# Who issues what in an edge pass: indices copied on GpSimd, SyncE's loads and stores spread over the pairs of a group

## The chip, the cores and the metric

The program runs on one core of one Trainium2 chip. The metric is the device time of one execution in microseconds (us), from the first to the last thing the core does; lower is better. Times given for a comparison are medians over several executions. TensorE (PE) does matmuls and transposes, VectorE (DVE) and ScalarE (ACT) elementwise work, GpSimd (POOL) elementwise work and indirect DMAs (gathers), and SyncE (SP) issues plain DMAs only. Each engine runs its own instruction stream in order; they meet through semaphores.

## The reference

A two-layer graph transformer with residual, then a mixture of experts, on 3125 nodes of 256 features and 50000 edges sorted by destination. For each layer:

```python
q = (x @ Wq + bq).reshape(n, H, C)          # n = 3125, H = 4, C = 64
k = (x @ Wk + bk).reshape(n, H, C)
v = (x @ Wv + bv).reshape(n, H, C)
e = (edge_attr @ We).reshape(-1, H, C)      # edge_attr: 50000 x 194
kj = k[src] + e
vj = v[src] + e
logits = einsum('ehc,ehc->eh', q[dst], kj) / sqrt(C)
m = segment_max(logits, dst)
ex = exp(logits - m[dst])
denom = segment_sum(ex, dst)
a = ex / (denom[dst] + 1e-16)
agg = segment_sum(vj * a[:, :, None], dst)
return agg.reshape(n, H * C) + x @ Ws + bs
```

The first layer reads the layernorm of x, the second the relu of the first; x plus the second is then put through a top-2-of-8 gated expert network.

## The kernel before, in words

The program is a row of stages: node products of layer 1 (`node_blocks`, "first"), the edge pass of layer 1, a chain pass that joins partial sums, the node products of layer 2 ("middle"), the edge pass of layer 2, a chain pass, the last node blocks and the experts. The change touches the two edge passes (`edge_pass`), and the loads that a node stage starts for the edge pass behind it (`EdgeLoads.first_group`).

**Slots, pairs, groups.** Edges are cut into 440 slots of 128 edges; a slot belongs to one window of 64 destination nodes. Slots i = 0 and i = 1 with the same p make a pair; PAIRS = 5 pairs (G = 10 slots) make a group u, and there are HALVES = 44 groups in a pass. Buffers of a group exist twice; `par` is the parity of the group. `stages` runs `stage(u, par, half2, has_a, has_c)` on every engine: three groups peeled, a loop over two groups at a time, one group peeled and a last call without a part a.

**What each engine does in stage u** (in this order for each pair p):
- PE: `features(u, p+2)`, the edge attributes of two pairs ahead times We (line 902; it waits for the pair's features `s_ft` and for the join of two pairs before, `s_ee`), `queries(p+1)` (lines 914 and 917, from `hotT`), `sums(u-1, p-1)` (line 929); once in a group two transposes (lines 937 and 945).
- DVE: `join` (line 1040) adds e to the gathered k and v rows; `product` (1051), `logits` (1058); once in a group the scans (1068, 1072), `maxima` (1081, 1083), `turned_hot` (1097, from `drow`, ahead of the join of pair 3) and `windows` (1090, ahead of the join of pair 4).
- ACT: `weigh` (982), `evacuate` to `res` (992), `odd_queries` (1000).
- POOL: for each pair two gathers of the k and v rows of its source nodes (line 872), addressed by `si`; it waits at the head of a group for the indices (`s_index`), and for each pair for `sums` of the pair ten pairs back, which frees `work`.
- SP: waits until group u-1 has been joined (`s_ee`), then `load_next`: the indices of group u+1 (line 214), the rows of nodes in two DMAs of 64 partitions each (line 209), ten feature loads (line 219), each with its tile number read from SBUF by `value_load` (line 203); then five stores of `res` to the partial sums (line 833): pairs 3 and 4 of group u-2, and pairs 0 to 2 of group u-1.

`wait_alone` (lines 82 to 85) is a wait followed by an increment of a semaphore on the waiting engine.

Of the kernel before, what the change touches and what calls it, by code (L numbers as in the profile page):

```python
# [20 lines left out]
P = 128  # L21
# [4 lines left out]
T = 392  # L26
EDGES = T * P
WIN = P // 2
# [3 lines left out]
G = 10  # L32
PAIRS = G // 2
# [27 lines left out]
ds = bass.ds  # L61
# [18 lines left out]
def wait_alone(eng, sem, value, passed):  # L80


    eng.wait_ge(sem, value)
    eng.sem_inc(passed, 1)  # L84


def kernel_program(nc, a):
    with ExitStack() as ctx:
# [24 lines left out]
        with EdgeLoads(nc, a, tables, k, 1) as loads:  # L113
            setup_and_first(nc, a, tables, k, loads)
            edge_pass(nc, a, tables, k, 1, loads, s_last[0])
        loads = edges.enter_context(EdgeLoads(nc, a, tables, k, 2))
        with ExitStack() as ahead:
# [6 lines left out]
                        (k["bias2nd"], a["bias2"][None, :].to_broadcast([P, 4 * D]))), places=True)  # L124
            node_blocks(nc, a, tables, k, "middle", loads, s_later=s_later[0])
        edge_pass(nc, a, tables, k, 2, loads, s_last[1])
        edges.close()
        k.update(x1=keep("x1", [P, NB, D]), scratch=keep("scratch", [P, NB, D]),
# [30 lines left out]
def semaphores(nc, ctx, prefix):  # L159

    mine = []

    def clear():
        nc.clear_and_free_semaphores(mine)
        nc.all_engine_barrier()
    ctx.callback(clear)

    def sem(name):
        mine.append(nc.alloc_semaphore(prefix + name))
        return mine[-1]  # L170
    return sem


class EdgeLoads:
# [22 lines left out]
    def column(self, u, i, p):  # L197
        return u * G + i * PAIRS + p

    def tile_of(self, sp, u, i, p):  # L200
        col = self.column(u, i, p)
        col = slice(col, col + 1) if isinstance(u, int) else ds(col, 1)
        return sp.value_load(self.k["slots"][0:1, 0, col], min_val=0, max_val=T - 1)

    def rows_of_nodes(self, sp, u, par):
        for i in range(2):
            lo = self.column(u, i, 0)
            rows = self.tables["local"][lo:lo + PAIRS] if isinstance(u, int) else self.tables["local"][ds(lo, PAIRS)]
            sp.dma_start(self.drow[i * WIN:(i + 1) * WIN, par], rows[None].to_broadcast([WIN, PAIRS, P])
                         ).then_inc(self.s_dr[par], 16)  # L210

    def index(self, sp, u, par):
        col = slice(u * G, (u + 1) * G) if isinstance(u, int) else ds(u * G, G)
        sp.dma_start(self.si[:, par], self.k["src_col"][:, col]).then_inc(self.s_index[par], 16)

    def features(self, sp, u, par, p):
        for i in range(2):
            t = self.tile_of(sp, u, i, p)
            sp.dma_start(self.ft[:, par, i, p],
                         self.a["ft"][ds(t, 1)].rearrange("o r c e -> r (o c) e")).then_inc(self.s_ft[par][p], 16)  # L220

# [534 lines left out]
def edge_pass(nc, a, tables, k, layer, loads, s_last):  # L756
# [5 lines left out]
    with ExitStack() as ctx:  # L762
        nm = f"e{layer}_"
        sb = lambda name, shape, dt=F32: ctx.enter_context(nc.sbuf_tensor(nm + name, shape, dt))
        sem = semaphores(nc, ctx, nm)
# [4 lines left out]
        we, ft, si, drow = loads.we, loads.ft, loads.si, loads.drow  # L770
        s_w, s_index, s_dr, s_ft = loads.s_w, loads.s_index, loads.s_dr, loads.s_ft
# [8 lines left out]
        s_e, s_q, s_ee, s_prod, s_lg, s_lT, s_scan, s_mT, s_diff, s_w8, s_seg, s_hotT, s_wv, s_sum, s_res, s_max, s_mcol = (  # L780
            sem(n) for n in ("e", "q", "eInSbuf", "prod", "logits", "turned", "scan", "maxT", "diff",
                             "expw", "seg", "hotT", "weighted", "sums", "res", "maxBack", "maxcol"))
        s_tpassed, s_ppassed, s_apassed, s_odd = sem("tpassed"), sem("ppassed"), sem("apassed"), sem("oddQueries")
        s_g = [[sem(f"gathered{i}_{p}") for p in range(PAIRS)] for i in range(2)]
        s_st = [sem(f"stored{i}") for i in range(2)]
        block = ctx.enter_context(nc.Block())

        def stages(eng, stage):

            stage(0, 0, 0, True, False)  # L790
            stage(1, 1, 0, True, True)
            stage(2, 0, 1, True, True)
            with eng.Fori(1, HALVES // 2 - 1) as i:
                stage(i * 2 + 1, 1, i, True, True)
                stage(i * 2 + 2, 0, i + 1, True, True)
            stage(HALVES - 1, 1, HALVES // 2 - 1, True, True)
            stage(HALVES, 0, HALVES // 2, False, True)

        def is_last(u):
            return isinstance(u, int) and u == HALVES - 1  # L800

        def early(u, n):

            return isinstance(u, int) and u < n
# [18 lines left out]
        def group(ap, u):  # L823
            return ap[:, u * G:(u + 1) * G] if isinstance(u, int) else ap[:, ds(u * G, G)]

        @block.sync
        def _(sp):
            def store(u, par, p):

                sp.wait_ge(s_res, u * PAIRS + (p + 1))  # L830
                lo = u * (G * WIN) + 2 * p * WIN
                rows = tables["part"][lo:lo + P] if isinstance(u, int) else tables["part"][ds(lo, P)]
                sp.dma_start(rows, res[:, par, p]).then_inc(s_st[par], 16)

            def stage(u, par, half2, has_a, has_c):
                if has_c:

                    sp.wait_ge(s_ee, u * PAIRS)
                if has_a and not is_last(u):
                    load_next(u, par)  # L840
                if has_c and not early(u, 2):
                    for p in range(PAIRS - 2, PAIRS):
                        store(u - 2, par, p)
                if has_c:
                    for p in range(PAIRS - 2):
                        store(u - 1, 1 - par, p)

            def load_next(u, par):
                loads.index(sp, u + 1, 1 - par)
                loads.rows_of_nodes(sp, u + 1, 1 - par)  # L850
                for p in range(PAIRS):
                    loads.features(sp, u + 1, 1 - par, p)

            stages(sp, stage)
            for p in range(PAIRS - 2, PAIRS):
                store(HALVES - 1, 1, p)
            for i in range(2):
                sp.wait_ge(s_st[i], 16 * PAIRS * (HALVES // 2))

        @block.gpsimd  # L860
        def _(pool):
            def stage(u, par, half2, has_a, has_c):
                if not has_a:
                    return
                wait_alone(pool, s_index[par], half2 * 16 + 16, s_ppassed)
                for p in range(PAIRS):
                    if not early(u, 2):

                        wait_alone(pool, s_sum, u * PAIRS + (p + 1 - 2 * PAIRS), s_ppassed)
                    for i in range(2):  # L870
                        g = i * PAIRS + p
                        nc.gpsimd.indirect_dma_start(work[:, par, i, p, KAT:SLOT], None, tables["kv"],  # L872
                                                     bass.IndirectOffsetOnAxis(si[:, par, g:g + 1], 0),
                                                     bounds_check=NP - 1, oob_is_err=False
                                                     ).then_inc(s_g[par][p], 16)

            def last_rows(c):

                until = min(HALVES - 1, (CR * (c + 1) - 1 + NW - 1) // G)
                for i in range(2):  # L880
                    wait_alone(pool, s_st[i], 16 * PAIRS * len(range(i, until + 1, 2)), s_ppassed)
                nc.gpsimd.indirect_dma_start(
                    k["last"][:, c], None, tables["part"][0:(until + 1) * G * WIN],
                    bass.IndirectOffsetOnAxis(k["chain_rows"][:, 0, c:c + 1].bitcast(U32), 0)).then_inc(s_last, 16)

            stages(pool, stage)
            for c in range(CH - 1):
                last_rows(c)
# [145 lines left out]
        def _(v):  # L1034
# [58 lines left out]

            def turned_hot(u, par, use):

                v.wait_ge(s_dr[par], use * 32)
                nc.vector.tensor_scalar(hotT[:, par], drow[:, par], k["own_n"][:, 0:1], None, ALU.is_equal  # L1097
                                        ).then_inc(s_hotT, 1)

# [815 lines left out]
```

## Time and profile before

| | |
|---|---|
| median of 3 executions | 2205.55 us (2205.21 to 2211.45) |
| profiled execution, its own time | 2207.72 us |
| its span, first to last instruction | 2206.0 us |
| mean granted TensorE clock | 0.947 |
| PE matmul busy | 1932.2 us (88%) |
| DVE busy | 1580.0 us (72%) |
| ACT busy | 1343.8 us (61%) |
| POOL busy | 1191.2 us (54%) |
| DMA, mean | 213 GB/s |

The profile is of one execution. A group of instructions is told by its line in the kernel, its engine, and what it writes and reads (out<-in). "Idle before" is time in which the engine had nothing running ahead of such an instruction, and what ended it. SPq is SyncE's sequencer, which issues the DMAs. Idle time of an engine that is not the bottleneck costs nothing. The share of busy time is a mean over stages with different limits; the change is in two stages only.

### The profile page before, as it was taken

The numbers are of one execution on the slowest core, as the hardware profiler recorded it, in microseconds if no ns is written. First come the engines' busy times: TensorE is split into PE (matmuls) and PEld (weight loads), VectorE is DVE, ScalarE is ACT, GpSimd is POOL, SyncE is SP. The second block draws the span as 40 slices with busy tenths as digits, with TensorE's granted clock in tenths as the row PEclk, the third lists the DMA queues.
The fourth block names the chain that finished last, engine by engine and source line by source line (L and its number), as shares of the span: only waits on it lengthen the run. The fifth ranks groups of instructions, "written<-read, shape, count | busy, mean of one in ns | idle before, by whom it ended". The sixth has DMA issues, their size and how long they took to land. (4 is left out here: it accounts for less than half of the span.)

```text
span 2206.0 us, 51506 instructions
## 1 busy us (share of the span) xinstructions
PE 1932.2 (88%) x9019; PEld 1179.8 (53%) x9020; DVE 1580.0 (72%) x2649; ACT 1343.8 (61%) x4751; POOL 1191.2 (54%) x1203
## 2 busy tenths in 40 slices
PE   5889999999999999498999999999999964399896
PEld 2346655555555555244565555555555544266654
DVE  7668888888888888565888888888888866522221
ACT  1228888887888887222588888888888853121111
POOL 3255655565656556243666556566555534255554
PEclk9999999999999999699999999999999975599998
DMA  5668888888888888665888888888888858523332
GB/s 174 172 195 251 256 255 250 249 251 246 257 249 255 250 246 252 204 193 174 259 246 252 249 254 254 253 253 257 252 251 257 246 180 279 175 44 54 52 53 32
DMA packets 344313, 470.45 MB, mean 213 GB/s; under 512 B 66427, under 2 KB 278883, under 8 KB 344262
## 3 DMA queue, kind: packets, MB, share of 16 engines
q0 software_dynamic: 85440, 230.94, 38.8%
q1 hardware_dynamic: 257982, 238.12, 34.5%
q10 hardware_dynamic: 840, 0.83, 0.1%
q8 instruction: 17, 0.28, 0.1%
q14 instruction: 34, 0.28, 0.0%
HBM read 393.44 MB, written 94.25 MB: 221 GB/s over the span
## 5 line engine op out<-in xcount | busy, mean ns | idle before, releaser
L872 POOL DMA_INDIRECT e_work<-kv_table,e_si x880 | 901.5, 1024 | 600.5 <-PE e_ps_s L929 310.5
L902 PE MATMUL e_ps_e<-e_we,e_ft 112*128 112x256 f32 x3520 | 883.7, 394 | 68.0 <-DMA e_ft<-in_ft 43.4
L982 ACT ACTIVATE e_work<-e_work 128x64 f32<-128x64 f32 x3440 | 868.1, 335 | 11.3
L902 PEld LDWEIGHTS e_ps_e<-e_we,e_ft 112*128 112x128 f32 x3520 | 638.0, 191 | 289.7 <-issue 155.2
L1040 DVE TENSOR_TENSOR e_work<-e_work,e_ps_e 128x1024 f32<-128x1024 f32 x440 | 534.0, 1214 | 47.5 <-DMA e_work<-kv_table,e_si 45.7
L1051 DVE TENSOR_TENSOR e_prod<-e_work,e_ps_q 128x512 f32<-128x512 f32 x440 | 297.9, 677 | 94.7 <-issue 93.5
L914 PE MATMUL e_ps_q<-q,e_hotT 64*128 x880 | 307.2, 429 | 15.7 <-issue 13.9
L1000 ACT COPY e_q_odd<-q 64x256 f32 x440 | 176.7, 402 | 223.8 <-issue 193.2
L917 PE MATMUL e_ps_q<-e_q_odd,e_hotT 64*128 64x256 f32 x880 | 307.5, 430 | 0.0
L1058 DVE TENSOR_REDUCE e_lg<-e_prod 128x8 f32<-128x512 f32 x440 | 299.3, 680 | 3.0
L929 PE MATMUL e_ps_s<-e_work,e_seg 128*64 128x264 f32 x1760 | 296.6, 418 | 1.7 <-issue 1.7
L914 PEld LDWEIGHTS e_ps_q<-q,e_hotT 64*128 64x128 f32 x880 | 130.0, 185 | 159.9 <-issue 159.9
L992 ACT COPY e_res<-e_ps_s 128x264 f32<-128x264 f32 x440 | 161.0, 366 | 69.6 <-PE e_ps_s L929 68.8
L929 PEld LDWEIGHTS e_ps_s<-e_work,e_seg 128*64 128x64 f32 x1760 | 89.0, 136 | 148.7 <-issue 144.0
L1844 ACT ACTIVATE x_hid<-x_ps_t 128x512 f32<-128x512 f32 x56 | 33.4, 597 | 209.5 <-PE x_ps_t L1803 209.5
L1756 POOL DMA_INDIRECT out<-x_y,x_rows x56 | 89.3, 1594 | 100.5 <-DMA out<-x_y,x_rows 71.9
L1867 DVE TENSOR_TENSOR x_pre<-x_ps_h,b 128x512 f32<-128x512 f32 x56 | 38.7, 692 | 143.8 <-PE x_ps_h L1793 143.8
L917 PEld LDWEIGHTS e_ps_q<-e_q_odd,e_hotT 64*128 64x128 f32 x880 | 130.0, 185 | 0.0
L1793 PE MATMUL x_ps_h<-w,x_zT 128*128 x224 | 111.2, 619 | 14.7 <-ACT x_zT L1838 12.2
L1097 DVE TENSOR_SCALAR e_hotT<-e_drow,own_n 128x640 f32<-128x640 bf16 x88 | 49.5, 562 | 98.3 <-DMA e_drow<-local_dst 90.7
L1813 PE MATMUL x_ps_y<-w,x_hid 128*128 x448 | 105.9, 379 | 0.8 <-ACT x_hid L1844 0.8
L1813 PEld LDWEIGHTS x_ps_y<-w,x_hid 128*128 128x128 f32 x448 | 85.1, 190 | 35.9 <-issue 27.3
(268 smaller groups left out, 1452.7 us busy)
## 6 DMA issues: line engine op xcount, KB each, us to landing
e_ft<-in_ft SPq DMA_DIRECT2D x880, 112.0 KB
partials<-e_res SPq DMA_DIRECT2D x440, 132.0 KB
e_drow<-local_dst SPq DMA_DIRECT2D x176, 80.0 KB
e_work<-kv_table,e_si POOLq DMA_INDIRECT x880
kv_table<-first_outs SPq DMA_DIRECT2D x25, 256.0 KB
kv_table<-middle_outs SPq DMA_DIRECT2D x25, 256.0 KB
w<-in_w1x SPq DMA_DIRECT2D x8, 512.0 KB, 7.8
w<-in_w2x SPq DMA_DIRECT2D x8, 512.0 KB, 8.0
```

The lines of the kernel that those rows point to most:

```text
L872: nc.gpsimd.indirect_dma_start(work[:, par, i, p, KAT:SLOT], None, tables["kv"], bass.IndirectOffsetOnAxis(si[:, par, g:g + 1], 0), bounds ...
L902: mm = nc.tensor.matmul(ps_e[:, pair_slot(par, p), i], ft[:, par, i, p, c], we[:, c], start=(c == 0), stop=(c == 1))
L914: nc.tensor.matmul(ps_q[:, 0, 0:D], hotT[half_rows(0), par, p], k["q"][half_rows(0), ds(window, 1)].rearrange("p o d -> p (o d)"), start=T ...
L917: mm = nc.tensor.matmul(ps_q[:, 1, 0:D], hotT[half_rows(1), par, p], q_odd[half_rows(1), p], start=True, stop=True)
L929: mm = nc.tensor.matmul(ps_s[i * WIN:(i + 1) * WIN, pair_slot(par, p), 0:ROW], seg[:, par, i * PAIRS + p], work[:, par, i, p, 0:ROW], star ...
L982: mul = nc.scalar.activation(row[:, h * HW:h * HW + C], row[:, VAT + h * C:VAT + (h + 1) * C], ACT.Copy, scale=row[:, h * HW + C:(h + 1) * ...
L992: nc.scalar.copy(res[:, par, p], ps_s[:, pair_slot(par, p), 0:ROW]).then_inc(s_res, 1)
L1000: nc.scalar.copy(q_odd[half_rows(1), p], k["q"][half_rows(1), ds(window, 1)].rearrange("p o d -> p (o d)")).then_inc(s_odd, 1)
L1040: nc.vector.tensor_tensor(rows, rows, ps_e[:, pair_slot(par, p), :, None, :].to_broadcast([P, 2, 2, D]), ALU.add).then_inc(s_ee, 1)
L1051: nc.vector.tensor_tensor(prod[:, pair_slot(par, p)], work[:, par, :, p, KAT:VAT], ps_q[:, :, 0:D], ALU.mult).then_inc(s_prod, 1)
L1058: nc.vector.tensor_reduce(own, prod[:, pair_slot(par, p)].rearrange("p t (h c) -> p t h c", h=H), AX.X, ALU.add).then_inc(s_lg, 1)
L1813: mm = nc.tensor.matmul(ps_y[:, s, 0:D], hid[:, s, c * P:(c + 1) * P], k["w2"][:, ds(e, 1), c].rearrange("p o d -> p (o d)"), start=(c == ...
```

## The change

GpSimd copies the ten indices of a group from `src_col` into `si` itself, at the end of its stage and behind a wait for the join of the group before, where SP had loaded them by a DMA. The wait at the head of a group is now for that copy (`s_taken`). SP no longer issues a group's loads in one go: for each pair p it waits until PE has finished `features(u, p)`, issues the two feature loads of `(u+1, p)`, and one store, of the pair nine pairs back. The node rows are one DMA over 128 partitions where they were two over 64, issued in step p = 0. The read of a tile number no longer has its runtime bounds check. DVE waits for 16 instead of 32 on the node rows' semaphore.

```diff
--- before.py
+++ after.py
@@ -197,25 +197,28 @@
     def column(self, u, i, p):
         return u * G + i * PAIRS + p
 
-    def tile_of(self, sp, u, i, p):
+    def columns(self, u):
+        return slice(u * G, (u + 1) * G) if isinstance(u, int) else ds(u * G, G)
+
+    def tile_of(self, u, i, p):
+
         col = self.column(u, i, p)
         col = slice(col, col + 1) if isinstance(u, int) else ds(col, 1)
-        return sp.value_load(self.k["slots"][0:1, 0, col], min_val=0, max_val=T - 1)
+        return self.nc.values_load_multi_w_load_instructions(
+            self.k["slots"][0:1, 0, col], engines=(mybir.EngineType.SP,), min_val=0, max_val=T - 1,
+            skip_runtime_bounds_check_because="slot_rows counts at most T begins, less one, and not below 0")[1][0]
 
     def rows_of_nodes(self, sp, u, par):
-        for i in range(2):
-            lo = self.column(u, i, 0)
-            rows = self.tables["local"][lo:lo + PAIRS] if isinstance(u, int) else self.tables["local"][ds(lo, PAIRS)]
-            sp.dma_start(self.drow[i * WIN:(i + 1) * WIN, par], rows[None].to_broadcast([WIN, PAIRS, P])
-                         ).then_inc(self.s_dr[par], 16)
+        rows = self.tables["local"][self.columns(u)].rearrange("(i q) e -> i (q e)", i=2)
+        sp.dma_start(self.drow[:, par].rearrange("p q e -> p (q e)"),
+                     rows[:, None].to_broadcast([2, WIN, PAIRS * P])).then_inc(self.s_dr[par], 16)
 
     def index(self, sp, u, par):
-        col = slice(u * G, (u + 1) * G) if isinstance(u, int) else ds(u * G, G)
-        sp.dma_start(self.si[:, par], self.k["src_col"][:, col]).then_inc(self.s_index[par], 16)
+        sp.dma_start(self.si[:, par], self.k["src_col"][:, self.columns(u)]).then_inc(self.s_index[par], 16)
 
     def features(self, sp, u, par, p):
         for i in range(2):
-            t = self.tile_of(sp, u, i, p)
+            t = self.tile_of(u, i, p)
             sp.dma_start(self.ft[:, par, i, p],
                          self.a["ft"][ds(t, 1)].rearrange("o r c e -> r (o c) e")).then_inc(self.s_ft[par][p], 16)
 
@@ -781,6 +784,7 @@
             sem(n) for n in ("e", "q", "eInSbuf", "prod", "logits", "turned", "scan", "maxT", "diff",
                              "expw", "seg", "hotT", "weighted", "sums", "res", "maxBack", "maxcol"))
         s_tpassed, s_ppassed, s_apassed, s_odd = sem("tpassed"), sem("ppassed"), sem("apassed"), sem("oddQueries")
+        s_spassed, s_taken = sem("spassed"), sem("taken")
         s_g = [[sem(f"gathered{i}_{p}") for p in range(PAIRS)] for i in range(2)]
         s_st = [sem(f"stored{i}") for i in range(2)]
         block = ctx.enter_context(nc.Block())
@@ -833,26 +837,24 @@
                 sp.dma_start(rows, res[:, par, p]).then_inc(s_st[par], 16)
 
             def stage(u, par, half2, has_a, has_c):
-                if has_c:
-
-                    sp.wait_ge(s_ee, u * PAIRS)
-                if has_a and not is_last(u):
-                    load_next(u, par)
-                if has_c and not early(u, 2):
-                    for p in range(PAIRS - 2, PAIRS):
-                        store(u - 2, par, p)
-                if has_c:
-                    for p in range(PAIRS - 2):
-                        store(u - 1, 1 - par, p)
-
-            def load_next(u, par):
-                loads.index(sp, u + 1, 1 - par)
-                loads.rows_of_nodes(sp, u + 1, 1 - par)
+
+
                 for p in range(PAIRS):
-                    loads.features(sp, u + 1, 1 - par, p)
+                    if has_a and not is_last(u):
+                        wait_alone(sp, s_e, u * PAIRS + (p + 1), s_spassed)
+                        loads.features(sp, u + 1, 1 - par, p)
+                    if p + 1 < PAIRS:
+                        if not early(u, 2):
+                            store(u - 2, par, p + 1)
+                    elif has_c:
+                        store(u - 1, 1 - par, 0)
+                    if p == 0 and has_a and not is_last(u):
+                        if has_c:
+                            wait_alone(sp, s_hotT, u, s_spassed)
+                        loads.rows_of_nodes(sp, u + 1, 1 - par)
 
             stages(sp, stage)
-            for p in range(PAIRS - 2, PAIRS):
+            for p in range(1, PAIRS):
                 store(HALVES - 1, 1, p)
             for i in range(2):
                 sp.wait_ge(s_st[i], 16 * PAIRS * (HALVES // 2))
@@ -862,7 +864,10 @@
             def stage(u, par, half2, has_a, has_c):
                 if not has_a:
                     return
-                wait_alone(pool, s_index[par], half2 * 16 + 16, s_ppassed)
+                if isinstance(u, int) and u == 0:
+                    wait_alone(pool, s_index[0], 16, s_ppassed)
+                else:
+                    wait_alone(pool, s_taken, u, s_ppassed)
                 for p in range(PAIRS):
                     if not early(u, 2):
 
@@ -873,6 +878,11 @@
                                                      bass.IndirectOffsetOnAxis(si[:, par, g:g + 1], 0),
                                                      bounds_check=NP - 1, oob_is_err=False
                                                      ).then_inc(s_g[par][p], 16)
+                if not is_last(u):
+
+                    if has_c:
+                        wait_alone(pool, s_ee, u * PAIRS, s_ppassed)
+                    nc.gpsimd.tensor_copy(si[:, 1 - par], group(k["src_col"], u + 1)).then_inc(s_taken, 1)
 
             def last_rows(c):
 
@@ -1093,7 +1103,7 @@
 
             def turned_hot(u, par, use):
 
-                v.wait_ge(s_dr[par], use * 32)
+                v.wait_ge(s_dr[par], use * 16)
                 nc.vector.tensor_scalar(hotT[:, par], drow[:, par], k["own_n"][:, 0:1], None, ALU.is_equal
                                         ).then_inc(s_hotT, 1)
 
```

## Rows read from the trace of the kernel before

**Rows 1.** The profile's page: span, and SP's DMA queue (packets, MB, share of 16 engines)

```profile
span 2206.0 us, 51506 instructions
...
q1 hardware_dynamic: 257982, 238.12, 34.5%
```

**Rows 2.** Windows: busy us of PE, PEld, DVE, ACT, POOL (x), PEclk, DMA share, GB/s

```profile
306.00:390.00 84.00, 79.14 (x403) 48.10 (x402) 67.94 (x102) 67.79 (x250) 48.42 (x48) 1.00 0.86 252
```

**Rows 3.** Timeline of SP (start us, us), one period of its loop

```profile
330.60 0.56 SPq L214 DMA_DIRECT2D e_si<-src_col  x1
331.36 1.16 SPq L209 DMA_DIRECT2D e_drow<-local_dst  x2
333.37 10.85 SPq L219 DMA_DIRECT2D e_ft<-in_ft  x10
344.55 2.94 SPq L833 DMA_DIRECT2D partials<-e_res  x5
347.72 0.56 SPq L214 DMA_DIRECT2D e_si<-src_col  x1
```

**Rows 4.** Line 945, once in a group: first and last start of each pass

```profile
L945 PE MATMUL e_ps_m<-ident,e_mT x44: 222/224/254, 162.0 to 894.6; 40*128 40x40 f32 x44
...
L945 PE MATMUL e_ps_m<-ident,e_mT x44: 222/224/253, 1065.3 to 1795.3; 40*128 40x40 f32 x44
```

**Rows 5.** Timeline of PE: line 945 of two groups, one pair's features between them

```profile
226.91 0.22 PE L945 MATMUL e_ps_m<-ident,e_mT 40*128 40x40 f32 x1
...
233.45 1.99 PE L902 MATMUL e_ps_e<-e_we,e_ft 112*128 112x256 f32 x8
...
243.08 0.22 PE L945 MATMUL e_ps_m<-ident,e_mT 40*128 40x40 f32 x1
```

**Rows 6.** Waits from 222 to 880 us of PE, PEld, DVE: total us, times, longest

```profile
PE e_ps_e L902 <- DMA e_ft<-in_ft: 19.9, 22, 1.8
...
PEld e_ps_e L902 <- DVE e_work L1040: 28.1, 23, 2.3
...
DVE e_hotT L1097 <- DMA e_drow<-local_dst: 47.2, 36, 2.5
```

**Rows 7.** SP's tile number read, 222 to 880 us: ns min/median/max

```profile
L203 SPq FUSED_REGOPS  x724: 42/152/159, 222.3 to 877.4; - x181
...
L203 SPq SEQ_ASSERT  x381: 18/18/23, 222.9 to 877.6; - x191
```

**Rows 8.** PE's sequencer at `wait_alone`, 222 to 880 us: ns min/median/max

```profile
L84 PEldq EVENT_SEMAPHORE  x499: 51/51/1547, 224.6 to 878.6; - x167
```

**Rows 9.** POOL: gathers' wait for line 348's copy (us, times); a copy of indices

```profile
  POOL su_inside L350: 20.4, 25
...
L1743 POOL COPY x_rows<-perm x26: 192/766/777, 1919.4 to 2168.5; 128x2 uint32 x16, 128x2 uint32<-128x2 uint32 x9, 128x6 uint32<-128x6 uint32 x1
```

**Rows 10.** Timeline of POOL and DVE: one pair's second gather, its join, hotT

```profile
225.81 1.01 POOL L872 DMA_INDIRECT e_work<-kv_table,e_si  x1 [0.31 <-issue]
...
231.86 1.22 DVE L1040 TENSOR_TENSOR e_work<-e_work,e_ps_e 128x1024 f32<-128x1024 f32 x1 [1.30 <-DMA e_work<-kv_table,e_si]
...
234.19 0.55 DVE L1097 TENSOR_SCALAR e_hotT<-e_drow,own_n 128x640 f32<-128x640 bf16 x1
234.65 1.21 DVE L1040 TENSOR_TENSOR e_work<-e_work,e_ps_e 128x1024 f32<-128x1024 f32 x1
```

**Rows 11.** Timeline of DVE: hotT waits for the node rows

```profile
335.45 0.55 DVE L1097 TENSOR_SCALAR e_hotT<-e_drow,own_n 128x640 f32<-128x640 bf16 x1 [0.79 <-DMA e_drow<-local_dst]
```

**Rows 12.** Timeline of SP in the first node stage: the flags' loads, SP's next DMA

```profile
54.53 2.13 SPq L298 DMA_DIRECT2D flags<-new_flags  x4
...
69.37 0.36 SPq L225 DMA_DIRECT2D e_we<-in_we  x1
```

**Rows 13.** The 25 gathers of line 350: issue to landing over the whole trace

```profile
L350 POOL DMA_INDIRECT su_inside<-in_dst,su_idx x25: 962/962/996, 27.8 to 132.0; - x25
...
DMA to landing us min/median/max: 2.4/2.6/11.6
```

## Prediction, written before the changed kernel ran

> **What bounds the kernel now.** I read the page first: 2206.0 us of span [rows 1], and PE nearly always busy. A stretch of either edge pass says the same: PE has work in 79.14 of 84 us at full clock (1.00), DMA is busy 0.86 of the time [rows 2]. So the question is what fills the rest, and who sets the pace. The once-a-group transpose gives it: 43 intervals in (894.6 - 162.0) us are 17.04 us a group, and in the second pass (1795.3 - 1065.3) / 43 = 16.98 [rows 4]. But a group can be shorter: 243.08 - 226.91 = 16.17 us [rows 5], early in the pass, before the average sets in. The waits tell what comes in between: PE waits for features (19.9 us in 38 groups), for joins (28.1), and DVE for the node rows (47.2 us) [rows 6]. All but the joins are SP's loads, and the joins are late where hotT, which stands ahead of one on DVE, is late. The timeline of SP explains it: indices at 330.60, node rows, ten feature loads, five stores, and the next indices at 347.72 [rows 3]. That is 17.12 us of issuing in which SP waits for nothing of size. SP is the bound, at 17.1 us a group, and PE, at 16.17, waits for it.
>
> The most that a free SP can give is therefore 732.6 + 730.0 - 86 x 16.17 = 72 us [rows 4, 5]. The profiled execution took 2207.7 us, the median of the runs is 2205.6; I subtract from the median.
>
> **SP's own time.** Indices gone: 331.36 - 330.60 = 0.76 us. Node rows: two DMAs take 333.37 - 331.36 = 2.01 less the first read of a tile number, about 1.35, so one of them saves 0.68 (0.5 if the one over 128 partitions is dearer to issue). The unchecked read: gone are the assertion (18 ns) and the operation ahead of it (152 ns) [rows 7], with gaps 0.25 at most; but what comes next will wait for the value in its place, at worst leaving 0.06. I take 0.15, nearer the middle, ten times: 1.5 us. Added are six `wait_alone`; one costs PE's sequencer 51 ns [rows 8], with its address arithmetic and gaps I take 0.15 (0.05 to 0.2), 0.9 us. Sum: 17.12 - 0.76 - 0.68 - 1.5 + 0.9 = 15.1 us a group, between 13.9 and 16.6. At 15.1 SP is below PE's 16.17, by 1.1 us. Behind SP's new waits stand only its own DMAs: features a whole group ahead of use, which end the waits of 19.9 us, and stores. The last store of group u-2 is issued in step 3 of stage u, and `evacuate` needs its buffer in stage u+1, over half a period later; that costs nothing while SP keeps pace.
>
> **POOL's copy.** Not in this trace in this place. A copy of two index columns took up to 0.77 us, and the gather behind a copy waited 20.4 / 25 = 0.82 us for its semaphore [rows 9]. So the first gather of a group starts up to 0.3 + 0.77 + 0.82 - 0.3 = 1.6 us later than `sums` allow, at least nothing (where it now waits as long for the indices' DMA). What covers it is the slack of a gather: the gather issued at 225.81 kept its join waiting for 1.30 us, and the join's end, 233.08, was still 0.37 ahead of the features that needed it, 233.45 [rows 5, 10]. That group took 16.17 us. So 1.67 us of lateness are free, and two gathers with their gap (2 x 1.0 + 2 x 0.3 = 2.6 us) gain on PE's 16.17 / 5 = 3.2 us per pair. I take nothing; without the cover it is a few tenths.
>
> **The node rows as one DMA.** This is the part that can turn the sign. Now each of the two DMAs has 64 partitions outermost in source and destination. The new source has a 2 outermost, then a stride of zero over 64, then 1280 bytes. First its urgency. The chain from PE's features (u, 0) to its features (u+1, 0), a period apart: SP's two feature loads 2 x 11.18 / 10 = 2.24 and a store 3.17 / 5 = 0.63 [rows 3], a wait 0.15, the issue 0.7, the landing L, hotT and the join behind it 235.86 - 234.19 = 1.67 [rows 10], features 1.99 [rows 5], handovers 0.2: 7.6 + L. At 16.17 a period L may be 8.6 us. Now it is 335.45 - 332.52 = 2.9 us at most in the group shown [rows 3, 11]. So the 47 us of waiting for node rows go too, unless the landing slows threefold.
>
> Then what the transfer does to others. SP's queue takes 0.345 x 16 x 2206 / 257982 = 47 ns per packet of 923 bytes [rows 1]. 128 pieces of 1280 bytes over all engines are 8 each, 0.4 us: nothing. A load with few rows outermost is slower in this trace: the four flags' loads, ten outermost, 1760 pieces of 512 bytes, were issued from 54.53 and SP was let on at 69.37 [rows 12]; 1760 x 0.047 / 16 would be 5.2 us, it took 14.8. Gathers that met them landed after up to 11.6 us, against a median of 2.6 [rows 13]. If the new DMA fell on two engines, each had 64 pieces, at 47 ns 3.0 us and by bytes 4.2. It would itself still land in time (2.9 + 3 to 4.2, below 8.6), but the gathers that meet it, up to 4.2 us late with 1.67 free, would hold PE for 0 to 2.5 us a group. Below nothing the cost cannot be. The gather of only one pair is behind the whole queue, and a queue that packets of two DMAs share is not worked off strictly in turn; I take 0.5 us, nearer the low end, because the cover lies there.
>
> The Trainium skill ("DMA: Bandwidth & Descriptors", Rules for kernel authors, and the section on why a DMA increments its semaphore by 16) says that a DMA from SP uses as many engines, up to 16, as divide the slowest dimension of size above one on both sides, and warns of a small outermost dimension, a broadcast among them. By that rule the new DMA runs on two engines, the flags' loads on ten; the slow flags' loads agree with it, and no row tells engines apart. The same rules advise one transfer over 128 partitions in place of two over halves, which speaks for the change.
>
> **The sum.** 2205.6 - 72 + 86 x 0.5 = 2177 us.
>
> **The rivals.**
> - *Forecast, chance 0.32*: SP is freed, the node rows' DMA takes part of the gain, 0.15 to 0.8 us a group: 2147 to 2202, likeliest 2177.
> - *Nothing in the way, 0.24*: the node rows spread or the slack takes them. 2205.6 - 72 = 2134, with 0.05 us a group left over 2138. For it: 16.17 is reached now with a late gather in the group [rows 5, 10]. Against: the flags' gathers [rows 13].
> - *The other side, 0.34*: the gathers behind the node rows are late by more than 1.67 + 0.84 = 2.5 us. From 0.84 us a group on, all that a free SP gives is lost. At the bounds' 3.0 to 4.2 us in full it is 1.3 to 2.5 us a group, 2246 to 2349; the likeliest is the low end of it and less, some 2240. This is the rule above taken at its word.
> - *SP stays the bound, 0.05*: the end of 16.6 us and more. 2205.6 - 86 x (17.0 - 16.6) = 2171 us, and the waits of [rows 6] stay, smaller.
> - *POOL late, 0.05*: the copy and its semaphore are dearer than 1.67 us; each tenth beyond is 8.6 us; around 2160.
>
> **How the numbers follow.** 0.3% (6.6 us) is about what a measurement of this kernel tells from no change. Slower by more holds most of the third case, 0.33; the same holds the edges of the first, third and fourth, 0.10; faster is the rest, 0.57. The range must reach to both full cases: 2133 below, where only jitter is left out, and 2248 above, which leaves out the worse part of the third case, about 0.15. The forecast's own range is 2147 to 2202.
>
> **What would show it.** SP: waits on PE (`s_e`) appear in its queue and its work is about 15 us a group; if not, SP stays the bound. PE: no waits for features. DVE: no waits of hotT for node rows; if they are there, L is over 8.6. DVE's join waiting for gathers, now small, is the price of the node rows; which pairs wait, and whether just behind the node rows' DMA, tells it from POOL's copy, which meets pairs 0 and 1. The interval of line 945: near 16.2, 16.7 or over 17. I am wrong if gathers wait more than a microsecond and a half in each group, or if one queued DMA over few engines holds up nobody.

## The result: 1.95% slower

The changed kernel took 2251.72 us (median of 4 runs, 2244.16 to 2256.64) against 2207.83 us of the kernel before on the same chip. The ratio is 1.0195, with a 95% interval of 1.0158 to 1.0231. The forecast was 2177 us and faster; the measured time lies outside its range, 2133 to 2248, by 4 us, and on the other side of no change. It is near the 2240 us named for the rival on the other side. Of the four runs each of e5 and e8 below, one ran at a lower granted TensorE clock than the rest (e5: 2606.8 us at 0.688; e8: 2349.7 us at 0.929) and is left out of medians and ratios.

Line numbers of the changed kernel differ a little: features are L912 (902 before), the join L1050 (1040), hotT L1107 (1097), the gather L877 (872), the node rows L213 (209), the read of a tile number L207 (203), the transpose L955 (945), and GpSimd's new copy is L885. First the page of the changed kernel, span and SP's DMA queue, which answer to [rows 1]:

```profile
span 2253.2 us, 50332 instructions
...
q1 hardware_dynamic: 242958, 237.66, 35.1%
```

Nearly the same bytes go through SP's queue (237.66 MB for 238.12). Next the waits of the changed kernel from 222 to 880 us, which answer to [rows 6] (engine, tile and line, what it waited for: total us, times, longest):

```profile
DVE e_work L1050 <- DMA e_work<-kv_table,e_si: 87.3, 57, 2.9
...
PE e_ps_e L912 <- DVE e_work L1050: 29.5, 42, 1.9
PEld e_ps_e L912 <- DVE e_work L1050: 19.1, 28, 2.1
```

and those of SP's sequencer in the same stretch, and of hotT:

```profile
SPq L84 <- PE e_ps_e L912: 120.8, 143, 3.6
```

```profile
its engine sat idle before it (us, times) until:
...
  DMA e_drow<-local_dst: 2.5, 3
```

In the kernel before, the joins' wait for gathers over the same stretch was

```profile
DVE e_work L1040 <- DMA e_work<-kv_table,e_si: 10.7, 22, 1.3
```

Read against [rows 6], two waits are gone: PE no longer waits for features, and hotT waits 2.5 us for node rows where it waited 47.2. SP has time to spare, 120.8 us of it. What took their place is the first row: the join waits for gathers, 87.3 us where it waited 10.7. PE in turn waits for the join (29.5 and 19.1). The gathers themselves, over the same stretch:

```profile
L877 POOL DMA_INDIRECT e_work<-kv_table,e_si x376: 1000/1006/1642, 221.7 to 879.5; - x188
...
DMA to landing us min/median/max: 3.6/4.5/5.6
```

The landing row is no measure of the delay: the view could place the landing of 38 of these 376 gathers only, all of them of a group's first pair, which is issued ahead of the node rows. The lateness by pair is read below, from the semaphore records.

The pace follows from the once-a-group transpose, which answers to [rows 4]:

```profile
L955 PE MATMUL e_ps_m<-ident,e_mT x44: 222/248/298, 164.6 to 915.0; 40*128 40x40 f32 x44
...
L955 PE MATMUL e_ps_m<-ident,e_mT x44: 223/251/298, 1090.9 to 1840.5; 40*128 40x40 f32 x44
```

The two passes take 750.4 and 749.6 us, 17.45 and 17.43 us a group, where before they took 732.6 and 730.0 [rows 4]. That is 37.4 us more in the two passes, and the stretch between them is 5.2 us longer (175.9 for 170.7). The medians of the whole differ by 43.9.

One group shows how it happens. SP, GpSimd and VectorE of the changed kernel, each from its own timeline (start us, us, instruction, and in brackets its idle time and what ended it):

```profile
319.25 0.61 SPq L213 DMA_DIRECT2D e_drow<-local_dst  x1
320.82 1.22 SPq L222 DMA_DIRECT2D e_ft<-in_ft  x2
```

```profile
310.70 0.20 POOL L885 COPY e_si<-src_col 128x10 uint32 x1
312.06 1.03 POOL L877 DMA_INDIRECT e_work<-kv_table,e_si  x1 [1.16 <-issue]
...
318.64 1.00 POOL L877 DMA_INDIRECT e_work<-kv_table,e_si  x1 [0.47 <-issue]
319.95 1.01 POOL L877 DMA_INDIRECT e_work<-kv_table,e_si  x1 [0.30 <-issue]
```

```profile
322.25 1.22 DVE L1050 TENSOR_TENSOR e_work<-e_work,e_ps_e 128x1024 f32<-128x1024 f32 x1 [0.42 <-DMA e_work<-kv_table,e_si]
...
327.70 1.22 DVE L1050 TENSOR_TENSOR e_work<-e_work,e_ps_e 128x1024 f32<-128x1024 f32 x1 [2.92 <-DMA e_work<-kv_table,e_si]
...
330.03 0.55 DVE L1107 TENSOR_SCALAR e_hotT<-e_drow,own_n 128x640 f32<-128x640 bf16 x1
330.49 1.21 DVE L1050 TENSOR_TENSOR e_work<-e_work,e_ps_e 128x1024 f32<-128x1024 f32 x1
```

The third pair's two gathers are issued at 318.64 and 319.95, on both sides of the node rows' DMA at 319.25. The second is issued by 320.96, and its join, just ahead of hotT, starts at 327.70 after 2.92 us of waiting; the last increment of the gathers' semaphore is at 327.59, so the data took some 6.6 us. The node rows themselves are there when hotT wants them (330.03, no wait). So the new DMA is not too late for its own reader; what stands beside it is late.

### The profile page after: what moved, and what is told of

The parts are those of the page before. It is cut to its first block and busy times, and to the rows that moved or that the text cites. A ratio compares the mean times of both kernels' runs of the same rounds, so it can differ in the third digit from the quotient of the medians.

```text
span 2253.2 us, 50332 instructions
## 1 busy us (share of the span) xinstructions
PE 1942.3 (86%) x9019; PEld 1183.4 (53%) x9020; DVE 1573.3 (70%) x2649; ACT 1349.9 (60%) x4751; POOL 1216.9 (54%) x1289
## 3 DMA queue, kind: packets, MB, share of 16 engines
q1 hardware_dynamic: 242958, 237.66, 35.1%
## 5 line engine op out<-in xcount | busy, mean ns | idle before, releaser
L877 POOL DMA_INDIRECT e_work<-kv_table,e_si x880 | 909.0, 1033 | 618.7 <-PE e_ps_s L939 335.2
L912 PE MATMUL e_ps_e<-e_we,e_ft 112*128 112x256 f32 x3520 | 883.8, 394 | 88.9 <-DVE e_work L1050 75.2
L912 PEld LDWEIGHTS e_ps_e<-e_we,e_ft 112*128 112x128 f32 x3520 | 638.6, 191 | 312.3 <-issue 191.4
L1050 DVE TENSOR_TENSOR e_work<-e_work,e_ps_e 128x1024 f32<-128x1024 f32 x440 | 534.9, 1216 | 228.2 <-DMA e_work<-kv_table,e_si 213.6
L731 PE MATMUL first_out<-first_w,first_zT 128*128 128x512 f32 x200 | 95.3, 622 | 0.0
```

The lines of the kernel that those rows point to most:

```text
L912: mm = nc.tensor.matmul(ps_e[:, pair_slot(par, p), i], ft[:, par, i, p, c], we[:, c], start=(c == 0), stop=(c == 1))
L1050: nc.vector.tensor_tensor(rows, rows, ps_e[:, pair_slot(par, p), :, None, :].to_broadcast([P, 2, 2, D]), ALU.add).then_inc(s_ee, 1)
```

## The experiments

All ratios are to the kernel before on the same chip, with 95% intervals. The chips differ: e1 to e4 ran on one, e5 to e7 on a second, e8 to e10 on a third, and the kernel before took 2209.3, 2205.5 and 2206.7 us there. A difference of medians across them is good to a few us.

| kernel | median us | ratio | interval |
|---|---|---|---|
| the change | 2251.7 | 1.0195 | 1.0158 to 1.0231 |
| e1: the change, node rows as two halves | 2160.2 | 0.9780 | 0.9757 to 0.9804 |
| e2: before, node rows as one DMA | 2263.4 | 1.0250 | 1.0234 to 1.0265 |
| e3: e1, indices by SP's DMA | 2144.4 | 0.9713 | 0.9697 to 0.9729 |
| e4: e1, reads checked | 2254.1 | 1.0197 | 1.0180 to 1.0213 |
| e5: the change, dimensions turned | 2150.8 | 0.9756 | 0.9736 to 0.9775 |
| e6: before, reads unchecked | 2144.2 | 0.9722 | 0.9706 to 0.9739 |
| e7: e6, GpSimd copies the indices | 2168.7 | 0.9840 | 0.9822 to 0.9859 |
| e8: e6, one narrow DMA more a group | 2313.8 | 1.0500 | 1.0454 to 1.0546 |
| e9: e6, one wide DMA more a group | 2153.0 | 0.9751 | 0.9735 to 0.9767 |
| e10: e6, GpSimd copies for nobody | 2151.1 | 0.9748 | 0.9726 to 0.9769 |

### Which part makes it slower: the first four

**e1**, the node rows in two halves again (shortened; VectorE's wait for them is again for 32):

```diff
-rows = self.tables["local"][self.columns(u)].rearrange("(i q) e -> i (q e)", i=2)
-sp.dma_start(self.drow[:, par]..., rows[:, None].to_broadcast([2, WIN, PAIRS * P]))
+for i in range(2):
+    sp.dma_start(self.drow[i * WIN:(i + 1) * WIN, par], rows[None].to_broadcast([WIN, PAIRS, P]))
```

> The changed kernel with one part undone: the node rows are again two DMAs over 64 partitions each. Theory (the merged DMA, two rows outermost in its source, holds up the gathers): DVE's waits for gathers fall from 213.6 us to under 60, the once-a-group interval to 16.2 to 16.4 us, the time to 2134 to 2150 us. Rival (POOL's copy, or spreading SP's loads over the pairs, is what costs): the gather waits stay over 150 us and the time over 2220 us.

**e2**, the kernel before with that edit alone, the other way round:

> The kernel before with the merged node-row DMA alone. Theory: the load lands some 8 us after its issue instead of 3 to 4; here it is issued inside stage u, about 5 us before hotT has to read it, so hotT waits some 4 us in each group and the time rises to 2400 to 2520 us. Rival (the merged DMA is harmless, and saves SP, the bound, 0.6 us a group): about 2150 us.

**e3**, e1 with `loads.index` back on SP (right after the node rows, both behind a wait for the last join of the group before) and without GpSimd's copy:

> e1 with the index copy undone: SP loads the indices by a DMA again, right behind the node rows, and POOL waits for that. Theory (the copy's lateness lies in the gathers' slack, and SP has room for 0.76 us more): within 0.3% of e1. Rival (the copy costs POOL time that shows): faster than e1 by over 10 us.

**e4**, e1 with `value_load` and its bounds check in place of the unchecked read:

> e1 with the bounds checks back on the tile numbers. Ten checks add 2.6 us a group (0.26 each: 1.12 us per feature load before, 0.88 after). Theory: SP's work goes from about 14 to 16.6 us a group, over PE's 16.17, so SP is the bound again: 16.6 to 16.9 a group, 2165 to 2195 us. Rival (SP has room for the checks): within 0.3% of e1.

e1 took 2160.2 us and e2 2263.4. So the single DMA costs 2251.7 - 2160.2 = 91 us in the new order, and 54 us (2.5%) in the old order too. e1 fell on the theory's side but missed its figures: 2134 to 2150 us was expected, and gather waits under 60 us over the whole trace, where 100.9 are left. What else is in it is GpSimd's copy (e3, below). For e2 I had expected 2400 to 2520 us, a late hotT in every group. That was wrong. VectorE's waits of e2 from 222 to 880 us are

```profile
DVE e_work L1039 <- DMA e_work<-kv_table,e_si: 74.8, 54, 3.1
DVE e_hotT L1096 <- DMA e_drow<-local_dst: 5.4, 10, 0.9
```

As in the change itself, the joins wait for gathers and hotT hardly waits for node rows; the lateness of the node rows themselves is not what sets the time. In e1 the gather waits, from 222 to 880 us, are

```profile
DVE e_work L1052 <- DMA e_work<-kv_table,e_si: 40.0, 69, 1.4
```

e3 took 2144.4 us: GpSimd's copy with its wait costs 16 us, in the expectation the rival's side and not mine.

e4 gave 2254.1 us where I had expected at most 2195. From 222 to 880 us its SP waits for nothing at all. Its node rows in two successive rounds, and hotT's wait over that stretch, read

```profile
408.24 1.20 SPq L213 DMA_DIRECT2D e_drow<-local_dst  x2
410.44 1.51 SPq L222 DMA_DIRECT2D e_ft<-in_ft  x2
...
425.67 1.19 SPq L213 DMA_DIRECT2D e_drow<-local_dst  x2
```

```profile
DVE e_hotT L1107 <- DMA e_drow<-local_dst: 66.3, 35, 3.5
```

With checks the new loop takes SP 425.67 - 408.24 = 17.43 us a group, more than the 17.12 of the old one [rows 3], though the indices are gone: 17.43 - 17.12 + 0.76 = 1.07 us for the six added waits, 0.18 each (an estimate, the rest of the loop taken as unchanged). SP is the bound again and hotT waits for node rows. The unchecked read is what pays for the rest, 94 us of it in this arrangement.

### Why one DMA delays the gathers: e5, e8, e9

Two things were open. Is it that one DMA does what two did, or how it is laid out? And is it the node rows' landing, or what they do to others?

**e5**, the changed kernel with the source's outer dimensions turned:

```diff
-rows[:, None].to_broadcast([2, WIN, PAIRS * P])
+rows[None].to_broadcast([WIN, 2, PAIRS * P])
```

> The changed kernel with its single node-row DMA left single and only the order of its source's two outer dimensions turned: partition outermost (64, then 2) in place of half outermost (2, then 64). Bytes, number of pieces, one instruction on SP and its place are unchanged. The rows land interleaved over the partitions, so the node rows that the comparison reads are those of the wrong half for most partitions: the part left wrong is the one-hot matrix of queries; its work is the same. Theory: in the changed kernel the node rows are carried by few DMA engines (the semaphore's increments number 2 to 3 a transfer where two half-size transfers gave 16 each), those engines then hold up the gathers issued just behind; spread again, the time falls to that of the version with two halves, 2160 us, or slightly below since one issue less is on SP: 2145 to 2165. Rival: a single transfer of this size (one issue of 0.61 us in place of two of 0.48, or all 128 destination rows in one queue entry) is what delays the gathers, whatever its order: it stays at 2240 to 2257.

It took 2150.8 us: 101 us less than the change, with the same bytes, the same number of pieces and the same single instruction in the same place. What this kernel leaves out: most partitions no longer get the rows of their own half, so the one-hot matrix made from them is false; the work on it is the same. A group of it, SP, then GpSimd, then VectorE:

```profile
308.70 0.59 SPq L213 DMA_DIRECT2D e_drow<-local_dst  x1
```

```profile
307.95 1.00 POOL L877 DMA_INDIRECT e_work<-kv_table,e_si  x1 [0.82 <-PE e_ps_s L939]
309.26 1.01 POOL L877 DMA_INDIRECT e_work<-kv_table,e_si  x1 [0.30 <-issue]
```

```profile
315.50 1.22 DVE L1050 TENSOR_TENSOR e_work<-e_work,e_ps_e 128x1024 f32<-128x1024 f32 x1 [1.61 <-DMA e_work<-kv_table,e_si]
...
317.83 0.55 DVE L1107 TENSOR_SCALAR e_hotT<-e_drow,own_n 128x640 f32<-128x640 bf16 x1
```

The order is that of the group shown for the change: the third pair's gathers on both sides of the node rows. Here the join starts 315.50 - 310.27 = 5.2 us after the second gather's issue ends, there 6.7. All in all the joins wait 40.2 us for gathers (222 to 880 us) where the change had 87.3.

From the trace's semaphore records, the node rows land 4.6 us after the end of their issue (median of 38) in e5, 4.2 in e1 and 7.9 (of 36) in the change. The same records show 129 and 131 increments for 44 transfers on each of the node rows' semaphores in the change, just under three a transfer; 695 for 44 in e5, about 16 each; and 1377 and 1398 for 88 half-size transfers before, about 16 each as well. The DMA packets agree: of a transfer's 128 pieces of 1280 bytes never more than 4 were in progress at once in the change, and first to last took 5.2 us (median); in e5 up to 15 were, and it took 2.6. So few engines carry the DMA whose outermost dimension is 2. The Trainium skill ("DMA: Bandwidth & Descriptors", Why a DMA increments its semaphore by 16 and not by 1) says that a DMA from SP uses the largest number of engines up to 16 that divides the slowest dimension above one on both sides; the traces and the turned dimensions agree with it. That the same row is read 64 times in a row is not the cause: the two halves of e1 read in that order too.

Which pairs wait tells the node rows from GpSimd's copy. The joins' waits for gathers issued from 222 to 880 us, by pair of the group (us in total; node rows are issued in the midst of the third pair's gathers in the change and e5):

| | 1st | 2nd | 3rd | 4th | 5th |
|---|---|---|---|---|---|
| the change | 1.1 | 5.4 | 68.5 | 9.6 | 0.3 |
| e5 | 7.3 | 3.8 | 28.0 | 0.6 | 0.4 |
| e1 | 8.6 | 4.9 | 22.2 | 2.5 | 1.2 |
| e3 | 1.6 | 5.3 | 14.2 | 9.2 | 3.5 |
| e6 | 2.4 | 1.5 | 6.8 | 5.6 | 5.9 |
| e7 | 13.7 | 1.2 | 6.6 | 4.7 | 3.5 |
| e8 | 0.2 | 0.0 | 4.8 | 80.3 | 4.1 |

In the change it is the third pair, in 33 of 38 groups. Its second gather landed a median of 6.2 us after the end of its issue, 4.4 in e5, while the first pair's took 3.5 in both. The copy shows at the first pair: 8.6 us against 1.6 (e1, e3) and 13.7 against 2.4 (e7, e6), which over two passes is 14 and 23 us. In the change the first pair waits 1.1 us.

Then the transfer that nobody waits for, added to e6 behind the node rows:

```diff
+wait_alone(sp, s_extra, u * 16, s_spassed)      # not in the first group
+rows = tables["local"][...].rearrange("(i q) e -> i (q e)", i=2)
+sp.dma_start(extra[:], rows[:, None].to_broadcast([2, WIN, PAIRS * P]))   # e9: rows[None], [WIN, 2, ...]
```

> The kernel before with unchecked reads (2144 us) and one more transfer a group, just behind the node rows and in the order of dimensions that the changed kernel uses (half outermost: 2, then 64): 128 rows of 1280 bytes into a tile that no instruction reads. Nothing waits for it but SP, a group later, before it writes the tile again. Theory (a transfer carried by two engines delays whatever else those engines carry): gathers issued behind it land later although nobody needs the extra data, DVE's waits for gathers rise from 34-40 to 70-90 us between 222 and 860 us, and the time rises to 2200-2260, most of what the merged node rows cost. Rival (the cost came of the node rows' own late landing, awaited by the one-hot comparison): nobody waits here, so 2144 to 2160, as much as the wide one.

> As the run with the extra narrow transfer, but with the partition outermost (64, then 2): same bytes, same count of pieces, same instruction count on SP, spread over the engines. Theory: 2144 to 2165 (0.6 us more of SP's time a group is covered, and 160 KB over 16 engines is short). Rival (the bytes alone, or SP's extra issue, delay the gathers): the same time as the narrow one, within 10 us.

The narrow one took 2313.8 us, the wide one 2153.0; e6, without either, 2144.2. The same 160 KB cost 170 us (2.0 us a group, over 86 intervals) or 9 us (6 by the ratios, hardly outside the noise). e8 lies above the 2200 to 2260 expected of it. The joins' waits for gathers in e8 and in e9, one row each:

```profile
DVE e_work L1049 <- DMA e_work<-kv_table,e_si: 89.5, 48, 3.8
```

```profile
DVE e_work L1049 <- DMA e_work<-kv_table,e_si: 28.6, 60, 1.3
```

and the landing in e8 of those gathers for which the view could tell it, 34 of a group's first pair:

```profile
DMA to landing us min/median/max: 5.0/6.2/7.9
```

(The profiled execution of e8 is its longest, 2349.7 us; its rows serve for the kind of wait, and the price is taken from the medians.) No instruction reads the extra tile, and SP's wait for it comes a group later. So the cost is what the transfer does to others, and it hangs on the order of its dimensions. Why e8 costs nearly twice what the merged node rows did, for the same transfer, was not separated: it comes on top of the node rows, in the old order of SP's steps, where the merged node rows themselves cost 54 us (e2).

### What the rest of the change is worth: e6, e7, e10

**e6** is the kernel before with the unchecked read and nothing else:

```diff
-return sp.value_load(self.k["slots"][0:1, 0, col], min_val=0, max_val=T - 1)
+return self.nc.values_load_multi_w_load_instructions(
+    self.k["slots"][0:1, 0, col], engines=(mybir.EngineType.SP,), min_val=0, max_val=T - 1,
+    skip_runtime_bounds_check_because=...)[1][0]
```

> The kernel before with nothing changed but the ten reads of a tile number a group, now without their bounds check. Before, SP takes 17.12 us a group and TensorE could take 16.17. A read with its load took 1.12 to 1.17 us with the check and 0.89 to 0.90 without it, so SP falls to 17.12 - 2.6 = 14.5 us a group. Theory (SP's own work alone was the bound, and the order of its steps costs nothing once it has 1.6 us to spare): 2207 less 44 groups x 0.95 us = 2165 at first, down to 2134 where the whole 72 us ceiling comes back; I expect 2135 to 2160. Rival (the old order, in which index, node rows and five pairs follow one wait for the end of the last join, leaves features or gathers late even when SP has time): 2170 to 2200.

(The "44 groups" in it are one pass; there are two, so at 0.95 us a group it is over 80 us, more than the ceiling of 72, and not a first part of it.) e6 took 2144.2 us, the same as e3 within the intervals (0.9722 and 0.9713). The pair-by-pair order with six waits and delayed stores is worth nothing that can be measured once the reads are cheap. SP in e6:

```profile
338.45 0.55 SPq L216 DMA_DIRECT2D e_si<-src_col  x1
339.21 1.15 SPq L211 DMA_DIRECT2D e_drow<-local_dst  x2
340.93 8.39 SPq L221 DMA_DIRECT2D e_ft<-in_ft  x10
349.58 4.74 SPq L835 DMA_DIRECT2D partials<-e_res  x5
354.96 0.55 SPq L216 DMA_DIRECT2D e_si<-src_col  x1
```

Ten loads with their reads take 8.39 us where they took 10.85 [rows 3]: 0.25 us a read. The period is 16.5 us, in which the stores take 4.74 us with their waits in place of 2.94: the slack is there.

**e7** adds GpSimd's copy and the two waits around it to e6 and takes SP's index DMA away; **e10** lets GpSimd do the same copy into a tile that nothing reads, without waiting for a join, and keeps SP's index DMA:

```diff
 # e10, after a group's gathers
+wait_alone(pool, s_taken, u, s_ppassed)         # its own copy a group back
+nc.gpsimd.tensor_copy(extra[:], group(k["src_col"], u + 1)).then_inc(s_taken, 1)
```

> The kernel before with unchecked reads and with GpSimd copying the group's indices; the order on SP is the old one and the node rows are two half-size DMAs. It prices the copy where SP is not the bound: theory, the copy and its wait for the last join hold the next group's gathers back and cost 10 to 20 us against the unchecked version alone, as they did in the new order (2160 against 2144). Rival: the 16 us there came of the different place of SP's index transfer and not of the copy; then this one is within 5 us of the unchecked version alone.

> The kernel before with unchecked reads (2144 us), its indices still carried by SP's transfer, and GpSimd copying the same 128x10 indices into a tile that nothing reads, after a group's gathers, with no wait for a join. Theory: it is the copy's time on GpSimd (0.20 us, and the pause of 1.16 us between it and the next gather, where pairs otherwise follow after 0.3 to 0.95) that delays the next group's first gathers: 2157 to 2170, like the version in which the copy is used (2169). Rival: the copy costs because it waits for the last join of the group before and because the gathers wait for it: without those waits 2142 to 2150.

e7 took 2168.7 us, e10 2151.1. So the copy with its waits costs 24 us here, somewhat above the 10 to 20 expected; 7 of them remain when nothing depends on it (6 by the ratios, whose intervals overlap). e10 lies 1 us above the rival's side of its expectation and well below the theory's: most of the price is in the waits, not in the copy's own time. GpSimd's timeline between two groups in e7, then in e10:

```profile
398.80 0.20 POOL L884 COPY e_si<-src_col 128x10 uint32 x1
400.16 1.03 POOL L877 DMA_INDIRECT e_work<-kv_table,e_si  x1 [1.16 <-issue]
```

```profile
395.64 0.20 POOL L882 COPY e_extra<-src_col 128x10 uint32 x1
396.49 1.03 POOL L875 DMA_INDIRECT e_work<-kv_table,e_si  x1 [0.65 <-issue]
```

From the copy's start to the next gather it is 1.36 us where the gather needs the copied indices, 0.85 where it doesn't, and two gathers follow each other after 0.30. The 0.5 us between the two and the copy's wait for the last join make up the other 17 us together; they were not priced apart.

## Why the prediction was wrong

Along one path of the runs, in shares of the time before: unchecked reads -2.8% (e6), new order of SP's steps -0.1% (e3, no difference), GpSimd's copy +0.7% (e1), the node rows' single DMA +4.2% (the change). Together +1.95%. The shares hold for this order of steps: in the change the copy's mark, the first pair's wait, is gone. Step by step of the prediction:

- **What bounds the kernel: right.** With SP's work cut and nothing else changed the time falls by 61 us (e6), and some 65 of the 86 groups of e3 and of e6 take at most 16.35 us, near the floor of 16.17 read from [rows 5]. The ceiling was 72 us; 61 of it came.
- **SP's own time: right in sum.** Forecast 15.1 us a group (13.9 to 16.6; the bounds named for its terms give 13.5 to 16.5). The change's SP waits 120.8 us in some 38 groups, 3.2 us of the 17.44 that a group takes, and so works about 14.2. The unchecked read gave 0.25 us and not 0.15, which lay at the upper bound named (assertion, the operation ahead of it, and 0.25 of gaps at most); a wait cost 0.18 and not 0.15; the single DMA is issued in 0.61 us where two took 1.16 [rows 3].
- **The copy on GpSimd: wrong, by 16 us** (24 in the old order). It was costed at nothing under 1.67 us of cover, read off one group in which a late gather did no harm. The delay, at most 1.6 us, was not underrated: copy and pause take 1.36 us. The cover was overrated, and by a misreading of [rows 10]: of the 1.67 us, 1.30 are time for which that join was already waiting, so only 0.37 was left for a further delay. Joins wait for gathers in the unhurried kernel as well (e3: 34.0 us between 222 and 860 us), so a gather that starts later is often a join that starts later.
- **The node rows' own urgency: right.** Chain 7.6 + L with L up to 8.6 us. They now land 7.9 us after issue (median; the forecast's own figures gave 5.9 to 7.1), and hotT waits 2.5 us from 222 to 880 us.
- **What the transfer does to others: the failed step.** "I take 0.5 us, nearer the low end, because the cover lies there." Measured: (2251.7 - 2160.2) / 86 = 1.06 us a group, and 2.0 us for the extra transfer of e8. The range, 0 to 2.5, held both, and the mechanism had been named: two engines with 64 pieces each, in front of gathers. Of its two parts, the delay was if anything overrated: the third pair's second gather lands 6.24 - 4.37 = 1.9 us later than in e5 (medians), where up to 4.2 was allowed. What failed is the cover of 1.67 us set against it. By the forecast's own rule 1.9 us late would have cost 0.2 us a group. But the third pair's joins wait in e5 already, 28.0 us in some 38 groups, and in the change 68.5: (68.5 - 28.0) / 38 = 1.1 us more a group, which is about the whole price. "The gather of only one pair is behind the whole queue" was true, and no ground for a low figure: one late join in each group is enough.
- **The sum.** With the runs' prices, 2205.6 - 61 + 16 + 91 = 2252; it closes because the runs lie on one path, and is no test. The choice between the rivals fell on [rows 5, 10], one quiet group, against [rows 13], where gathers behind loads over few rows landed after up to 11.6 us instead of 2.6. The second was the row of the same kind as the question and should have weighed more.

The best of these kernels is the smallest edit: the kernel before with the reads unchecked, 2144.2 us (0.9722); e3, with the new order as well, is level with it.

## What to carry to other kernels

Before two DMAs are made one, look at the outermost dimension of the source as the instruction has it (the destination's was not varied here): bytes, pieces and SP's time can all be better and the kernel slower, and the loss shows as waits for another queue's transfers, not for the one that was changed. Where a latency-tight stream such as gathers shares the DMA engines, price a new transfer by the nearest row in which such a stream met one like it, and count as slack only what is left behind the wait that is there already, in all groups and not in one. When one engine's issuing is the bound, take the cheapest instruction off it first (here a bounds check) and measure that alone before work moves to another engine.

## What the runs showed of the hardware

- One 160 KB load from broadcast rows, nobody waiting for it, costs 170 us over 86 groups with 2 outermost and 9 us or less with 64 outermost (e8, e9 against e6).
- A transfer over few engines delays more than itself: the gather issued just behind it landed after a median of 6.2 us in the change (4.4 in e5), and feature loads, which SP issues behind it, after up to 10.7 us (4.9 in e5).
- The check of a read's value on SP costs 0.25 us: 2.5 of 17.1 us a group (e6 against before).
- From the start of a 0.20 us copy on GpSimd to the next gather it is 0.85 us, and 1.36 us where that gather reads what the copy wrote; two gathers follow each other after 0.30 (e10, e7).
